# A fixed order of TensorE's streams per three steps in an attention and expert block, and shift rows on GpSimd's DMA queue

**Profile.** How to read it: one execution, slowest core, us unless ns; L and a number is a source line. 1 busy time by engine, 2 the same in 40 slices (tenths; PEclk the granted TensorE clock), 3 DMA queues, 4 the chain that set the end, 5 groups by cost and what they waited for, 6 DMA issues and landing times.

```text
span 493.4 us, 10176 instructions
## 1 busy us (share of the span) xinstructions
PE 442.3 (90%) x3798; PEld 196.1 (40%) x3798; DVE 403.1 (82%) x607; ACT 358.1 (73%) x547; POOL 93.5 (19%) x219
## 2 busy tenths in 40 slices
PE   2797999999999999999999899998999869999996
PEld 2342222222222222222222222222243658789895
DVE  5878689989899898998989988899867267868777
ACT  1552688788787888887888878888877407577882
POOL 5818464010310001000001000010002021122310
PEclk9896699999999999999999999999999796999999
DMA  5122201130211202112021120211000100100003
GB/s 145 31 35 24 44 4 28 15 36 12 33 25 19 37 8 35 23 21 34 10 35 22 24 32 12 35 21 22 5 5 8 37 0 0 28 17 17 7 1 85
DMA packets 19360, 12.74 MB, mean 26 GB/s; under 512 B 7176, under 2 KB 16240, under 8 KB 19312
## 3 DMA queue, kind: packets, MB, share of 16 engines
q1 hardware_dynamic: 18640, 11.31, 14.9%
q10 hardware_dynamic: 288, 0.59, 0.5%
q0 software_dynamic: 384, 0.20, 0.2%
HBM read 3.37 MB, written 1.05 MB: 9 GB/s over the span
## 4 chain that ended last, share of the span: by engine, by line
PE 43%; DVE 43%; issue 7%; ACT 4%; SPq 2%; DMA 2%; POOL 0%; DVEq 0%; ACTq 0%
DVE tile_max L654 36%; PE ps L974 11%; PE ps L1076 10%; PE ps L960 6%; PE ps L942 5%; PE ps L1087 5%; ACT probs L571 3%; PE ps L888 1%; DMA x_sb<-in_L_attn_qkv_dram 1%; DVE neg_max L661 1%; DVE xn L647 1%; PE ps L1062 1%; PE ps L1024 1%; SPq L286 1%; PE ps L1016 1%
## 5 line engine op out<-in xcount | busy, mean ns | idle before, releaser
L654 DVE TENSOR_REDUCE tile_max<-ps 128x2 f32<-128x1024 f32 x256 | 297.4, 1216 | 38.7 <-PE ps L942 38.7
L571 ACT ACTIVATE probs<-ps 128x1024 f32<-128x1024 f32 x341 | 265.5, 808 | 64.4 <-PE ps L960 28.2
L960 PE MATMUL ps<-QS,KS 51*128 51x512 bf16 x512 | 140.2, 389 | 11.4 <-ACT probs L571 6.2
L974 PE MATMUL ps<-probs,VS 128*9 128x256 f32 x2048 | 144.4, 384 | 0.4 <-ACT probs L571 0.3
L942 PE MATMUL ps<-KS,QS 48*128 48x512 bf16 x512 | 119.1, 394 | 17.5 <-DVE tile_max L654 11.0
L960 PEld LDWEIGHTS ps<-QS,KS 51*128 51x128 bf16 x512 | 36.6, 94 | 113.8 <-ACT probs L571 57.6
L974 PEld LDWEIGHTS ps<-probs,VS 128*9 128x9 f32 x2048 | 39.3, 90 | 68.4 <-issue 34.8
L397 POOL TENSOR_TENSOR max_parts<-neg_max,zeros 128x8 bf16<-128x8 f32 x32 | 6.4, 201 | 274.3 <-DVE neg_max L661 274.3
L942 PEld LDWEIGHTS ps<-KS,QS 48*128 48x128 bf16 x512 | 26.8, 94 | 65.9 <-DVE tile_max L654 52.9
L594 ACT ACTIVATE h2T<-ps,b2T 128x512 f32<-128x512 f32 x32 | 21.9, 690 | 18.0 <-PE ps L1076 17.9
L722 DVE TENSOR_TENSOR h_parts<-h1T,h_parts 128x512 fp32r<-128x512 f32 x32 | 21.8, 687 | 14.6 <-ACT h_parts L591 14.4
(11 more groups left out here) (119 smaller groups left out, 275.6 us busy)
## 6 DMA issues: line engine op xcount, KB each, us to landing
attnT<-o_sb SPq DMA_DIRECT2D x128, 8.0 KB
KS<-k_parts SPq DMA_DIRECT2D x30, 48.0 KB
QS<-q_parts SPq DMA_DIRECT2D x30, 48.0 KB
x_sb<-in_L_attn_qkv_dram SPq DMA_DIRECT2D x4, 256.0 KB, 5.3
QS<-max_rows SPq DMA_DIRECT2D x64, 3.0 KB
w<-in_L_ffn_w_dram SPq DMA_DIRECT2D x16, 64.0 KB, 2.0
sums<-o_sb SPq DMA_DIRECT2D x64, 2.0 KB
out_dram<-xg SPq DMA_DIRECT2D x4, 256.0 KB, 2.4
```

The source lines that it names most:

```text
L571: nc.scalar.activation(probs[:, first % NH:first % NH + wide, :], ps[:, bank:bank + wide, :], ACT.Exp, scale=SCALE).then_inc(probs_rdy, wide)
L654: nc.vector.tensor_reduce(tile_max[:, (i // KT) % 4, i % KT, :], ps[:, bank:bank + 2, :], AX.X, ALU.max).then_inc(tile_done, 1)
L960: mm(ps[:, ST0 + h % 3, :], KS[r:r + ROWS, slot, kt * P:(kt + 1) * P], QS[r:r + ROWS, slot, half * HALF:(half + 1) * HALF], start=True, st ...
L974: ins = mm(ps[c * 32:c * 32 + D + 1, AV, 0:QW], VS[:, 2 * n + a, kt, 0:D + 1], probs[:, (2 * i + a) % NH, q * QW:(q + 1) * QW], start=(kt ...
```

**Starting point.**

| what | before |
|---|---|
| time, median of 3 runs | 493.21 us (491.37 to 496.83) |
| the profiled execution: time, span | 495.27 us, 493.4 us |
| TensorE busy (matmul) | 442.3 us, 90% of the span |
| VectorE busy | 403.1 us, 82% |
| ScalarE busy | 358.1 us, 73% |
| GpSimd busy | 93.5 us, 19% |
| mean granted clock of TensorE | 0.953 of full speed |

**Computes.**

```python
mod = (silu(c) @ wmod).reshape(2, 6, 1, 128)             # shifts, scales and gates
h = layernorm(x) * (1 + ca) + sa
q, k, v = split(h @ w_in + b_in)                         # 16 heads of 8 features
attn = softmax(einsum('bshd,bthd->bhst', q, k) / sqrt(8))
x = x + ga * (einsum('bhst,bthd->bshd', attn, v) @ w_out + b_out)
h = layernorm(x) * (1 + cb) + sb
cw = top-2 weights of softmax(h @ gate_w.T + gate_b)     # 8 experts
x = x + gb * sum_e cw[e] * (relu(relu(h @ w1[e] + b1[e]) @ w2[e] + b2[e]) @ w3[e] + b3[e])
```

**Modification.** TensorE's order repeats every three steps (a turn `j`): two key scores, V steps, a key score, V steps, a row score, V steps, two key scores, V steps, a row score, V steps, a key score, V steps, a row score, V steps. A list made ahead, `attend_places`, gives each V step a place among the seven: a step stands three steps behind its key scores, and a round's first V step stands at least four places behind the last of the round before. ScalarE's order follows the same places. `shift_rows` goes from SyncE's DMA queue to GpSimd's, right after the same round's `split_max`. Two small pieces of the head of the stage move by two and one steps.

```diff
@@ -199,27 +199,28 @@
 
             return QK0 + 2 * min(g, 1) + j
 
+        LAG, REST = 3, 4
         CLUSTERS = STEPS * 2 // 3 + 1
-
-        def ahead_of(k):
-
-            return AHEAD + 3 * k // 2
-
-        def turns():
-
-            out, nxt, ended = [], 0, False
-            for k in range(CLUSTERS):
-                late, mine, limit = ended, [], (3 * k - 3) // 2
-                ended = False
-                while len(mine) < 2 and nxt <= limit and not ended:
-                    mine.append(nxt)
-                    ended = nxt % KT == KT - 1
-                    nxt += 1
-                out.append((late, mine))
-            return out, nxt
-
-        TURNS, LEFT = turns()
-        TAIL = next(k for k in range(CLUSTERS) if ahead_of(k) >= STEPS)
+        TURNS = (CLUSTERS + 1) // 2 + 1
+        TAIL = (STEPS - AHEAD + 2) // 3
+
+        def attend_places():
+
+            places, waiting, since = {}, [], 0
+            for place in range(7 * TURNS):
+                since += 1
+                j, slot = divmod(place, 7)
+                waiting += {0: [3 * j - LAG, 3 * j - LAG + 1], 3: [3 * j - LAG + 2]}.get(slot, [])
+                while waiting and (waiting[0] % KT or since >= REST):
+                    i = waiting.pop(0)
+                    if 0 <= i < STEPS:
+                        places.setdefault(place, []).append(i)
+                        if i % KT == KT - 1:
+                            since = 0
+            return places
+
+        ATTENDS = attend_places()
+        ENDED = {place: i // KT for place, steps in ATTENDS.items() for i in steps if i % KT == KT - 1}
 
         def stacks_landed(n):
 
@@ -288,14 +289,6 @@
                         sp.dma_start(QS[rows, slot, :], q_parts[at, 0:wide, tok]).then_inc(stack_in[slot], 16)
                         r += wide * D
 
-            def shift_rows(u):
-                n, half, slot = parts_of(u)
-                sp.wait_ge(rows_rdy, u + 1)
-                for a in range(2):
-                    row = a * GROUP + R0
-                    sp.dma_start(QS[row:row + PARTS, slot, half * HALF:(half + 1) * HALF],
-                                 max_rows[a * PARTS * CH:(a + 1) * PARTS * CH, u % 4, :]).then_inc(shift_in[u % 4], 16)
-
             def head_rows(u):
                 n, half, slot = parts_of(u)
                 g = group_of(u)
@@ -320,17 +313,13 @@
 
             first_pair(sp, 0)
             stack_pair(1)
-            shift_rows(0)
             stack_pair(2)
-            shift_rows(1)
             for e in range(2):
                 raw_weights(e, e)
                 raw_last(e, e)
             sp.dma_start(b1T[:, :, None], b1.rearrange("n (d u) -> d n u", u=1), allow_slow_non_contiguous=True).then_inc(b12_in, 16)
             sp.dma_start(b2T[:, :, None], b2.rearrange("n (d u) -> d n u", u=1), allow_slow_non_contiguous=True).then_inc(b12_in, 16)
             for u in range(ROUNDS):
-                if u + 2 < ROUNDS:
-                    shift_rows(u + 2)
                 head_rows(u)
                 n = (u + 1) // 2 + 2
                 if u % 2 == 1 and n < PAIRS:
@@ -399,6 +388,14 @@
                 link(nc.gpsimd.tensor_tensor(mid, rest[0], wide, ALU.add))
                 nc.gpsimd.tensor_tensor(lo, rest[0], mid, ALU.subtract).then_inc(parts_rdy, 1)
 
+            def shift_rows(u):
+                n, half, slot = parts_of(u)
+                pool.wait_ge(rows_rdy, u + 1)
+                for a in range(2):
+                    row = a * GROUP + R0
+                    nc.gpsimd.dma_start(QS[row:row + PARTS, slot, half * HALF:(half + 1) * HALF],
+                                 max_rows[a * PARTS * CH:(a + 1) * PARTS * CH, u % 4, :]).then_inc(shift_in[u % 4], 16)
+
             def late_parts(g, j):
 
                 hi_rdy, parts, rdy = ((q_hi, q_parts, q_rdy), (k_hi, k_parts, k_rdy))[j]
@@ -458,6 +455,7 @@
 
             for u in range(ROUNDS):
                 split_max(u)
+                shift_rows(u)
                 if u == 0:
                     residual_gates()
                 if u == 1:
@@ -571,18 +569,28 @@
                 nc.scalar.activation(probs[:, first % NH:first % NH + wide, :], ps[:, bank:bank + wide, :], ACT.Exp,
                                      scale=SCALE).then_inc(probs_rdy, wide)
 
-            for k, (late, steps) in enumerate(TURNS):
-                exponentials(3 * k, 2)
-                done = [t // KT for t in steps if t % KT == KT - 1]
-                if done and not late:
-                    window(done[0])
-                if k < CLUSTERS - 1:
-                    exponentials(3 * k + 2, 1)
-                if k == 0:
+            def ended(j, slots):
+
+                for slot in slots:
+                    if 7 * j + slot in ENDED:
+                        window(ENDED[7 * j + slot])
+
+            for j in range(TURNS):
+                if 2 * j < CLUSTERS:
+                    exponentials(6 * j, 2)
+                if j == 0:
                     rows_of_max(1)
-                if done and late:
-                    window(done[0])
-            output(ROUNDS - 1)
+                ended(j, (0,))
+                if 2 * j < CLUSTERS - 1:
+                    exponentials(6 * j + 2, 1)
+                ended(j, (1, 2))
+                if 2 * j + 1 < CLUSTERS:
+                    exponentials(6 * j + 3, 2)
+                ended(j, (3, 4))
+                if 2 * j + 1 < CLUSTERS - 1:
+                    exponentials(6 * j + 5, 1)
+                ended(j, (5, 6))
+
 
             def hidden(e, slot, layer, g):
                 act.wait_ge(hid_mm, hid_count(e, layer, g))
@@ -742,7 +750,7 @@
                 max_tile(i)
                 if i % KT == KT - 1:
                     max_join(i // KT)
-                if i == AHEAD - 1:
+                if i == AHEAD - 2:
                     dve.wait_ge(bvo_mm, 1)
                     nc.vector.tensor_tensor(bout_bc[:, :], ps[:, ST0 + 1, 0:P], bout_bc[:, :], ALU.add).then_inc(bvo_rdy, 1)
 
@@ -1002,7 +1010,7 @@
                 if i == KT + 4:
                     pe.wait_ge(gates_raw, 1)
                     max_transpose(0)
-                if i == 16:
+                if i == 14:
                     value_bias()
             pe.wait_ge(v_rdy, G)
             pe.wait_ge(stacks_set, 2)
@@ -1025,36 +1033,50 @@
                              start=True, stop=True)
                 ins.then_inc(y_mm, 1)
 
-            for k, (late, steps) in enumerate(TURNS):
-                key_scores(3 * k)
-                key_scores(3 * k + 1)
-                if not late:
-                    for i in steps:
-                        attend(i)
-                if k == 0:
+            def attends(j, slot):
+
+                for i in ATTENDS.get(7 * j + slot, []):
+                    attend(i)
+
+            for j in range(TURNS):
+                if 2 * j < CLUSTERS:
+                    key_scores(6 * j)
+                    key_scores(6 * j + 1)
+                if j == 0:
                     max_transpose(1)
-                if k < CLUSTERS - 1:
-                    key_scores(3 * k + 2)
-                for i in range(ahead_of(k), min(ahead_of(k + 1), STEPS)):
-                    row_scores(i, (k + 1) % 2)
-                if late:
-                    for i in steps:
-                        attend(i)
-                if k == TAIL + 1:
+                attends(j, 0)
+                if 2 * j < CLUSTERS - 1:
+                    key_scores(6 * j + 2)
+                attends(j, 1)
+                if j < TAIL:
+                    row_scores(AHEAD + 3 * j, 0)
+                if j == TAIL:
                     pe.wait_ge(tile_done, STEPS)
                     spread_sums(0)
-                if k == TAIL + 2:
+                if j == TAIL + 1:
+                    project_out(0)
+                attends(j, 2)
+                if 2 * j + 1 < CLUSTERS:
+                    key_scores(6 * j + 3)
+                    key_scores(6 * j + 4)
+                attends(j, 3)
+                if AHEAD + 3 * j + 1 < STEPS:
+                    row_scores(AHEAD + 3 * j + 1, 1)
+                if j == TAIL:
                     spread_sums(1)
-                if k == TAIL + 3:
-                    project_out(0)
-                if k == TAIL + 4:
+                if j == TAIL + 1:
                     project_out(1)
-                if k == TAIL + 7:
+                if j == TAIL + 4:
+                    xn_transposes(1, G, 1)
+                attends(j, 4)
+                if 2 * j + 1 < CLUSTERS - 1:
+                    key_scores(6 * j + 5)
+                attends(j, 5)
+                if AHEAD + 3 * j + 2 < STEPS:
+                    row_scores(AHEAD + 3 * j + 2, 0)
+                if j == TAIL + 3:
                     xn_transposes(0, G, 0)
-                if k == TAIL + 8:
-                    xn_transposes(1, G, 1)
-            for i in range(LEFT, STEPS):
-                attend(i)
+                attends(j, 6)
 
             def gate(g):
```

**After the run.** The kernel now needs 4.3% less time.

The changed kernel takes 473.64 us (median of 4 runs, 469.93 to 476.62) against 493.62 us for the kernel before beside it: the ratio is 0.9573, with a 95% interval of 0.9515 to 0.963, so some 20 us are gone.

What follows compares the result with a forecast made beforehand. VectorE's tiles were taken to bound the steady stretch, their idle time being waits for row scores. 493.2 us, minus 14 us of idle time regained, plus 1 us for the lag, gave 480 us, range 469 to 492.

Steps and rivals of the forecast that it cites:

- the run of V products: TensorE, before a row score: two 0.98 us V streams around 0.32 us of key scores cause VectorE's few, long waits.
- the shift rows matter less: SyncE's queue: rows copied at 209.39 us, issued at 212.62 us, yet key scores waited only 0.9 us in all.
- 14 of 26 us: VectorE's idle time in the tile stage outside its first part: about 14 of 26 us expected back.
- 1 us for the lag: End of the kernel: the V steps' longer lag was to add about 1 us.
- No two row scores are adjacent: TensorE's new order: row scores stand singly, each with at most two V steps since the one before; no size given.
- The other side: Key scores wait 1 us for shift rows in each of 32 rounds: about 510 us; slower by over 1% 0.11.

**Why the prediction came out near, and which of its steps failed.**

The forecast was 480 us (469 to 492), and 473.64 us was measured. The direction and the bound were right: VectorE's tiles set the pace, and its waits for row scores were what could be given back. But the size was too small and two steps were wrong.

**Main cause.** The old order placed, once per round, V steps behind the row scores and ahead of the next pair of key scores. This place held VectorE up in two ways, 2.97 us of every 31.2 us. Together with the V steps of the next turn it put three or four of them between two row scores, with no gap in TensorE's work: three of VectorE's four waits, 2.17 us. And it left ScalarE without key scores (1.18 us in one such turn), whose late exponential then held up TensorE's stream: the fourth wait, 0.80 us. In the new order no V step stands between a turn's last row score and the pair of key scores behind it, the next key score after V steps is always a single one, and at most two V steps stand between two row scores.

The runs show this in steps, all with the shift rows on GpSimd's queue. The old order took 497.11 us (ratio 1.0027, 1.0008 to 1.0045). Without the runs of three and four V steps it took 490.96 us (ratio 0.9945, 0.9912 to 0.9979). With no V step in the late place at all it took 483.3 us (ratio 0.9781, 0.9723 to 0.9839). With such a place put into the changed kernel, and long runs with it, the gain was gone (ratio 1.0008, 0.9958 to 1.0058); a granted clock of 0.99 from 150 to 330 us, against 1.00 in the changed kernel, is a small part of that. So taking the late place away is worth about half of the gain; where the rest comes from is only narrowed down, under "Left open". All of it hangs on the second half of the change, the relief of SyncE's queue: without that the new order took 499.06 us.

**Step that failed: the run of V products.** The prediction put VectorE's waits down to two V streams in front of one row score: those of the late turn (which are the next round's first V steps, not a round's last, as it had them) and those of the turn behind it. For three of the four waits the trace bears it out; as the whole cause it fails. Taking the second stream away, so that no such run was left, gave some 4 us (491.21 us, ratio 0.9924, 0.9889 to 0.9959), and 490.96 us with the shift rows on GpSimd's queue too: VectorE's wait moved to 1.45 us at one row score, because ScalarE then waited 1.48 us for key scores. Taking the late V steps away as well was worth a further 1.6% (ratio 0.9945 to 0.9781), twice what the runs alone were worth (1.0027 to 0.9945). The path over ScalarE, which the prediction counted as having slack (31.1 us idle in 180), is what it lacks.

**Step that failed: "the shift rows matter less".** It weighed the 3.2 us that these rows came late, and key scores' 0.9 us of waits for them in 180 us. What counted was how full SyncE's queue was: 19.8 us of issues in every two rounds of 21.4 us. Two rounds of the changed kernel take 18.7 us, which such a queue can't follow. With the shift rows left on SyncE the new order took 499.06 us (ratio 1.0061, 1.0039 to 1.0083), part of it by a granted clock of 0.94 from 150 to 330 us; of the transfers that TensorE's weight loads waited for it was mostly the stacks, up to 2.8 us at a time. With the finished rows taken off SyncE in their place, it took 469.02 us (ratio 0.9506, 0.9475 to 0.9536): either relief of that queue does. The move alone, with the old order, took 497.11 us (ratio 1.0027), since the old pace just fitted. So neither half of the change gains alone, and it is luck that the forecast held here: the move of the shift rows, which it held for minor, was part of the change, and without it the time lies above its range. The Trainium skill, page "DMA: Bandwidth & Descriptors", section "Issuing engines are not separate DMA queues", says that DMAs from several engines share the same 16 DMA engines, and that issuing from more of them saves only the sequencer's time to start them, usually small beside the DMA itself. The trace agrees that the 16 engines were not what was short: they were 0.18 busy before and 0.20 after from 150 to 330 us. The time to start the transfers was not small here: 28 issues of 0.57 to 0.78 us filled SyncE's 19.8 of 21.4 us.

**Term mis-sized: 14 of 26 us.** VectorE's idle time before tiles fell by 21.6 us (38.7 to 17.1), not 14. ScalarE's lack of slack, the reason given for the rest, was no limit: its own idle time fell from 31.1 to 17.6 us of 180.

**Term that did not show: 1 us for the lag.** The last V product starts 1.3 us after the last exponential in both kernels (384.6 - 383.3 us before, 361.4 - 360.1 us after). Counted in the program, the lag is hardly longer: in the middle of the stage two of three V steps stand behind the same three key scores as before, and one of three behind the next three. With two steps of lag instead of three the kernel took 469.08 us (ratio 0.9473, 0.943 to 0.9517, against 0.9573, 0.9515 to 0.963), so if the third step costs anything the two intervals, which just touch, don't settle it.

**"No two row scores are adjacent"** was named as part of the gain and isn't: with two of three in succession the kernel took 473.09 us (ratio 0.9538, 0.9509 to 0.9568).

**The other side.** 32 rounds of 1 us wait for the shift rows on GpSimd's queue did not come: they landed a median of 2.1 us after issue, and from 150 to 330 us no key score waited for them.

**Left open.** Some 10 us lie between the old order without its late place (483.3 us) and the changed kernel. The third step of lag and the single row scores are ruled out by the runs with each of them undone. Counted in the program, the changed kernel with two of three row scores in succession (473.09 us) takes its key and row scores in the same order as that old one, so what is left lies in where the V steps stand. Behind a round's end that old order takes two V steps in each of several turns to catch up, where the new one mostly goes on with two and one. In the trace of that old order TensorE runs two such turns without a pause from 216.90 to 220.78 us, and VectorE has waited 0.50 us at their end. This fits VectorE's 9.6 us of idle time in 180 us against 3.1 us, but it was not isolated.

**What to carry to other kernels.**

In a stream that feeds two engines in turn, ask of each piece of work which engine starves while it runs, and place it behind what that engine needs next; the engine that shows the wait may be the second to starve. Before a faster order is tried, add up the issues of every DMA queue per period: a queue that is 93% issues (19.8 of 21.4 us) showed hardly a wait for its shift rows at the old pace (0.9 us in 180), and stopped the new one. When two limits stand this close, each half of a change can measure as nothing (ratios 1.0061 and 1.0027 here), and only the pair shows the gain (0.9573).

**What the runs showed of the hardware.**

An issue on SyncE's queue took 0.57 to 0.78 us and didn't follow the size of the transfer: 0.72 us for a stack of 48 KB, 0.78 us for 3 KB of shift rows, 0.57 us for 2 KB of sums. GpSimd issued the shift rows in 0.55 us each. And with the new order held up by SyncE, where TensorE's weight loads had waited up to 2.8 us for stacks, the granted clock was 0.94 from 150 to 330 us, so not all of it at the 2.4 GHz level; in the same stretch of the kernels before and after the change it was 1.00.
